# Pairwise field products: which pages stores take, and how far ahead fields are loaded

**Profile.** The page is one execution under the profiler, slowest core; times in us unless marked ns, Lnnn a source line. Parts: engine busy times, 40 slices in busy tenths (PEclk is TensorE's granted clock), DMA queues, the critical chain, the costliest instruction groups (busy, mean ns, idle before and its releaser), DMA issues.

```text
span 822.0 us, 9195 instructions
## 1 busy us (share of the span) xinstructions
PE 769.5 (94%) x3312; PEld 623.6 (76%) x3312; DVE 680.1 (83%) x582; ACT 150.4 (18%) x389; POOL 245.6 (30%) x364
## 2 busy tenths in 40 slices
PE   4999999999999979997999999998989999999991
PEld 3788888888877767776787778776768888888881
DVE  2999999989988877895888788896969989989992
ACT  3332222112222112120212121110201221221200
POOL 6553333223333132231313131231311331322310
PEclk9999999999999999999999999999999999999996
DMA  8899999999999999999999999999979999999997
GB/s 348 316 427 424 426 426 429 428 427 427 426 427 427 430 430 425 425 430 427 408 412 429 415 421 421 420 401 389 407 283 399 425 430 427 426 428 427 426 431 322
DMA packets 38637, 338.51 MB, mean 412 GB/s; under 512 B 4288, under 2 KB 4288, under 8 KB 14144
## 3 DMA queue, kind: packets, MB, share of 16 engines
q1 hardware_dynamic: 25776, 296.50, 85.6%
q10 hardware_dynamic: 12816, 41.42, 12.8%
HBM read 48.50 MB, written 289.41 MB: 411 GB/s over the span
## 4 chain that ended last, share of the span: by engine, by line
PE 49%; DMA 36%; DVE 9%; issue 2%; POOL 1%; SPq 0%; ACT 0%; DVEq 0%; ACTq 0%
DMA out_dram<-pages 35%; PE prod_ps L273 16%; PE prod_ps L274 16%; PE prod_ps L275 16%; DVE pages L370 8%; DMA pages<-x_dram 1%; DVE x_lo L345 1%; POOL x_lo L237 1%; DVE pages L375 0%; SPq L194 0%; ACT x_hi L314 0%; SPq L184 0%; DVEq L147 0%; POOL w_lo L229 0%; SPq L188 0%
## 5 line engine op out<-in xcount | busy, mean ns | idle before, releaser
L370 DVE TENSOR_TENSOR pages<-prod_ps,pages 128x1024 f32<-128x1024 f32 x550 | 645.7, 1217 | 99.6 <-DMA out_dram<-pages 72.1
L273 PE MATMUL prod_ps<-x_hi,w_hi 128*128 128x512 f32 x1104 | 436.3, 395 | 36.0 <-DVE pages L370 19.0
L274 PE MATMUL prod_ps<-x_lo,w_hi 128*128 128x512 f32 x1104 | 433.7, 393 | 0.0
L275 PE MATMUL prod_ps<-x_hi,w_lo 128*128 128x512 f32 x1104 | 433.6, 393 | 0.0
L229 POOL TENSOR_TENSOR w_lo<-w_sb,w_hi 128x128 fp32r<-128x128 f32 x276 | 131.3, 476 | 521.2 <-ACT w_hi L301 515.2
L273 PEld LDWEIGHTS prod_ps<-x_hi,w_hi 128*128 128x128 f32 x1104 | 209.2, 190 | 95.1 <-issue 33.5
L275 PEld LDWEIGHTS prod_ps<-x_hi,w_lo 128*128 128x128 f32 x1104 | 209.4, 190 | 44.5
L274 PEld LDWEIGHTS prod_ps<-x_lo,w_hi 128*128 128x128 f32 x1104 | 209.1, 189 | 41.9
L301 ACT CAST w_hi<-w_sb 128x128 fp32r<-128x128 f32 x276 | 82.1, 299 | 621.1 <-PE prod_ps L275 611.6
L237 POOL TENSOR_TENSOR x_lo<-pages,x_hi 128x512 fp32r<-128x512 f32 x84 | 115.3, 1375 | 25.8 <-ACT x_hi L314 23.1
L314 ACT CAST x_hi<-pages 128x512 fp32r<-128x512 f32 x112 | 69.1, 622 | 20.0 <-PE prod_ps L275 9.3
## 6 DMA issues: line engine op xcount, KB each, us to landing
out_dram<-pages SPq DMA_DIRECT2D x112, 2048.0 KB, 18.5
out_dram<-pages SPq DMA_DIRECT2D x51, 1024.0 KB, 13.9
pages<-x_dram ACTq DMA_DIRECT2D x23, 1024.0 KB, 12.8
w_sb<-w_dram ACTq DMA_DIRECT2D x66, 256.0 KB, 10.2
pages<-x_dram SPq DMA_DIRECT2D x5, 1024.0 KB, 11.7
pages<-x_dram SPq DMA_DIRECT2D x4, 256.0 KB, 4.1
out_dram<-pages SPq DMA_DIRECT2D x4, 256.0 KB, 14.2
w_sb<-w_dram SPq DMA_DIRECT2D x3, 256.0 KB, 7.5
```

Of the source, the lines that this page charges most:

```text
L273: nc.tensor.matmul(prods[:, cols(b)], hi[:], x_hi[g % X_SLOTS][:], start=True, stop=False)
L274: nc.tensor.matmul(prods[:, cols(b)], hi[:], x_lo[g % X_SLOTS][:], start=False, stop=False)
L275: nc.tensor.matmul(prods[:, cols(b)], lo[:], x_hi[g % X_SLOTS][:], start=False, stop=True).then_inc(prod_ready, 1)
L370: nc.vector.tensor_tensor(page[k][:, half], prod_ps[q % 2][:, half], src[:, half], ALU.mult).then_inc(piece_done, 1)
```

**Old kernel.**

- median of 3 runs: 823.13 us (822.73 to 824.14)
- the profiled execution: its own time; its span: 823.88 us; 822.0 us
- TensorE busy: 769.5 us (94%)
- VectorE busy: 680.1 us (83%)
- GpSimd, ScalarE busy: 245.6 us (30%), 150.4 us (18%)
- HBM read, written: 48.50 MB, 289.41 MB
- mean rate over the span: 412 GB/s by the DMA packets
- granted TensorE clock, mean: 0.984
- chain that ended last: TensorE 49%, DMA 36%, VectorE 9%

**Reference program.**

```python
F = x.shape[1]                                   # 24
pairs = list(itertools.combinations(range(F), 2))   # 276 pairs (i, j), i < j
p = einsum('bpe,pef->bpf', x[:, pi, :], W) * x[:, pj, :]
```

**Modification.** Three things differ, all in the plan made on the host. A coupled store takes, of the pairs of neighbouring free pages, the one whose more recently freed page has been free longest; it took the first in the list of free pages. The fields of the rows of the first two parts are loaded up to 21 pairs ahead of their row instead of 10, which puts two more loads ahead of the first pair. The fields of all later rows are loaded 7 pairs ahead instead of 10. Sizes, engines and the bytes moved are the same; which pages are used, and so which stores are coupled, follows from the plan.

```diff
-X_AHEAD = 10
+
+X_AHEAD_EARLY = 21
+X_AHEAD = 7
...
         for r, (i, _, nth) in enumerate(rows[1:], 1):
-            loads[max(0, self.first[r] - X_AHEAD)].append((i, nth))
+            ahead = X_AHEAD_EARLY if r < EARLY - 1 + TWICE else X_AHEAD
+            loads[max(0, self.first[r] - ahead)].append((i, nth))
...
                 low = [k for k in free if k % 2 == 0 and k + 1 in free]
+                low.sort(key=lambda k: max(free_since[k], free_since[k + 1]))
                 enough = len(free) >= ENOUGH_FREE and low != []
```

**After the run.** Run time went down by 0.79%.

The kernel with the change takes 816.96 us (median of 4 runs, 816.07 to 818.21) against 823.3 us (median of 4 runs, 822.73 to 824.14): a ratio of 0.9921, 95% interval 0.9906 to 0.9937, or 6.5 us less (5.2 to 7.7).

The account below looks back on a forecast made before the run. The prediction took transfers as the limit, with TensorE's limit close by. Early loads 5 us plus later loads 4 to 5 us, nothing counted for page choice, made about 9 us: 814 us, range 804 to 823.

Parts of the forecast that it names:

- the second term: Later rows' fields loaded seven instead of ten pairs ahead: freed pages return some 30% of 16 us, 4 to 5 us.
- What bounds the kernel: Whole kernel: transfers, 338.51 MB at about 428 GB/s, 791 us; the missing 31 us are slices below that rate.
- Early loads: First 41 us, at 333 GB/s, have room for about 3.9 MB; two or so loads moved there save 5 us.
- Later loads: Twentieth to thirty-first slices: few pages cap the rate; pages kept three of ten pairs more return 4 to 5 us.
- The choice of pages: Coupled stores: older neighbouring pages may save a little on waits; counted as nothing.
- The feared loss: Fields landing 1.2 us late at each of the 17 later rows: 20 us against the 9, and 834 us.

**Why the prediction was right, and where a term was mis-sized.**

The forecast was 814 us, in a range of 804 to 823, from a sum of 9 us: 5 us for the early loads, 4 to 5 us for the later ones, nothing for the choice of pages. The change measured 816.96 against 823.3 us, 6.5 us less (5.2 to 7.7). The main cause is the loads moved into the start, where the transfers had idle time while they set the pace later: alone they took 4.4 us off (820.0 against 824.13 us). The rest is one wait for a store that became shorter: the later loads alone took 1.6 us off (822.04 against 824.13 us). The total came out in the range although the second term had its mechanism wrong.

**What bounds the kernel: held.** The prediction took the transfers as the limit, 338.5 MB at about 428 GB/s, and looked for slices below that rate. Counted in fortieths of the span, what the slices lacked fell by 5.4 us and the span of the profiled execution by 5.6 us. Filled slices before and after run at 425 to 433 GB/s. The Trainium skill, page "DMA: Bandwidth & Descriptors", section "Where 436 GB/s comes from", gives 435.2 GB/s for the SBUF ports, says that for transfers between HBM and SBUF the HBM side, about 358 GB/s per core, binds, and calls a measured 425 GB/s near the first. The trace agrees with the first as a ceiling, no slice being above 433 GB/s; the second does not bind here, where one core runs with 289 MB of writes and 48.5 MB of reads at a mean of 412 GB/s, and the measurement decides.

**Early loads, 5 us: right in mechanism and nearly in size.** With them alone the second slice of 20.5 us moved 404 instead of 317 GB/s, 1.78 MB more, which is 4.2 us at 428 GB/s; the time fell by 4.4 us (3.4 to 5.4). That it is idle time filled, and not the forward move as such, shows where four further fields were loaded ahead of the first pair: 819.18 us, a ratio of 0.9937 against 0.9947, so 0.8 us more, within the noise, where four loads are 4 x 1.05 MB / 428 GB/s = 10 us of transfers.

**Later loads, 4 to 5 us: the term that was mis-sized, with a wrong mechanism.** Alone they took 1.6 us off (0.9 to 2.5; 822.04 against 824.13 us). Two steps of the reasoning failed.

- The prediction put the hole at 596 to 616 us (288 GB/s) down to few free pages, and expected a page kept free for three of ten pairs to return 30% of everything lacking in the middle. The hole is one wait. The first coupled store (two neighbouring pages sent together, 2 MB) after the stretch of single stores, at pair 202, took a page that had been filled three pairs earlier, and VectorE stood for 5.79 us until that store had landed (fifteen of its sixteen completions were there at the start of the wait, at 600.49 us, the last came at 606.28 us). With the loads of the kernel before and only that one coupling given up, the wait was 0.40 us, the window rose to 395 GB/s, TensorE was busy for 20.00 of its 20.00 us, and the time fell by 2.3 us (821.58 against 823.65 us); the store of pair 202 could then also go out before pair 203 was done, and no run separates that from the older page. Loading seven pairs ahead shifts the round of pages so that pair 202 meets one filled four pairs earlier, and the wait is 3.36 us: one pair less, not a share of the lack. In that run the last matmul ends 4.2 us earlier than before, 805.5 to 801.4 us, and all but 0.2 us of it is won between the starts of pairs 203 and 205: 2.4 us are the shorter wait, and 1.6 us are matmuls at full speed, since before, TensorE stood idle for 3.5 us and its granted clock then was 0.50 from 608 to 610 us (0.43 us a matmul instead of 0.23), where with the shorter wait the clock stayed at 1.00. Pages held for a shorter time before that gained next to nothing, 0.16 us by pair 203. That these 4.2 us are of the size that was forecast is luck.
- The sum counted every microsecond of lack returned as one off the end. With the later loads alone the last matmul ended 4.2 us earlier and the span only 2.8 us: from the last matmul to the end took 17.8 instead of 16.5 us. With the changed kernel it took 17.9 us, and with the one coupling given up 19.7 us. What the middle gained was partly given back in the last stores; in the time of the whole kernel 1.6 us were left.

The Trainium skill, page "Perfetto Trace Analysis", section "Optimization Strategy", reads gaps that repeat over a stretch as possibly too few buffers. Here the largest lack was no such repeating gap but a single one (288 GB/s in one window of 20 us), which names the buffer at fault: the trace shows how old the store was that the wait ended with.

**The choice of pages, nothing: held.** Alone it measured a ratio of 1.0003 (0.9994 to 1.0012), and the change without it 817.39 against 824.13 us, ratio 0.9914 (0.9901 to 0.9928), as good as with it. VectorE's waits on stores were 72.5 us with it alone and 72.1 us without.

**The feared loss, fields that land late: did not come.** The prediction gave a load some six pairs, 16 us, and priced 1.2 us of delay at each of 17 rows, 834 us in all. By the code it is five pairs: with the later loads alone a field was issued at 196.01 us and could have been rounded at 209.92 us, 13.9 us later. Even so only two of the 17 rows were waited for, for 1.87 and 0.92 us on ScalarE, and TensorE was busy for 204.95 of the 205 us in which that happened.

**What to carry to other kernels.**

Where transfers set the pace later, loads are worth moving into a start that has transfer time idle; in this kernel that paid up to the point where the start was full, and little or nothing beyond, so count the megabytes that the first slices lack. A dip in the rate is worth reading first as a single wait, by asking how old the store or load was that ended it; where a plan changes from small to large buffers, the first large one may sit on the newest page, as it did here. Then follow the wait to TensorE: an idle time there can be paid twice, once as idle and once at a lower clock. And a gain in the middle has to be followed to the last store: from the last matmul to the end the time can grow while everything before it gets shorter.

**What the runs showed of the hardware that was not expected.**

The end of the kernel hangs on a small part of the DMA engines. In the last 4 us before the change the share is 0.05 of the sixteen engines, less than the 1/16 = 0.0625 of one engine that never rests, at 21 GB/s; after the change it is the same, and the full rate ends earlier:

```profile
804.40:808.40 4.00, 0.00 (x0) 0.00 (x0) 0.00 (x0) 0.00 (x0) 0.00 (x0) 0.50 1.01 422
808.40:812.40 4.00, 0.00 (x0) 0.00 (x0) 0.00 (x0) 0.00 (x0) 0.00 (x0) 0.50 0.64 251
812.40:816.40 4.00, 0.00 (x0) 0.00 (x0) 0.00 (x0) 0.00 (x0) 0.00 (x0) 0.50 0.05 19
```

The window before the last has fallen from 0.80 to 0.64, and where the hole in the middle was taken away altogether the last 8 us had 0.10 and 0.05.

The completions of the transfers show why. The trace has sixteen for each, 4288 for the 268 transfers of the kernel before, and one of the sixteen lags. Before the change, the last completion of a store came behind the fifteenth by a median of 0.5 us between 100 and 200 us, of 7.6 us between 500 and 600 us, of 1.2 us between 620 and 660 us, right behind the hole, and of 2.7 us behind 780 us. Without the hole it was still 4.5 us between 620 and 660 us, and 5.8 us at the end. By these rows the lag is worked off where the other engines idle, and a hole filled in the middle lengthens the end: of the 3.2 us by which the time after the last matmul grew with the one coupling given up, 3.1 us are this lag, and with the later loads alone 1.1 of 1.3 us. With the changed kernel it is only 0.3 of 1.4 us (3.0 us at the end); the other fifteen, too, finished 1.1 us later after the last matmul.

The lag is also what VectorE waited for. Fifteen completions of the store behind the wait of 5.79 us had come by 600.49 us, when VectorE was just done with the pair before (600.50 us), and the sixteenth came at 606.28 us. Over the whole kernel before, 76 of the 78 us of its waits of 0.12 us or more that ended with a store's landing lay behind the fifteenth completion. Which engine lags, whether it is always the same, and why, the records do not say.

The four last stores of 256 KB landed a median 14.2 us after their issue before the change, and 15.7 us with the change:

```profile
out_dram<-pages SPq DMA_DIRECT2D x4, 256.0 KB, 15.7
```
